# Audio tower: the masks behind two top-64 searches move from VectorE to GpSimd, with new orders of the work

## What was changed

`select` goes. `take_top` writes the 64th value of its tiles into a buffer of its own (`cuts`), and GpSimd, which had no stage 4, masks tile by tile: a comparison that writes `mask` and a product. There is one `mask` buffer. The order strings of all five engines are new.

```diff
-POOL_ORDER = ("2132313331112113211")
+POOL_ORDER = ("21344424431333114442144113121")
...
-SP_ORDER = ("1121212111111124")
+SP_ORDER = ("1112211211111124")
...
+        def pool_stage4(pool, b):
+
+            def keep_top(j, t, ready, done):
+                pool.wait_ge(ready.s, ready(b, t + 1))
+                if j or t:
+                    before = G["sel3"](b, t) if j and t else G["sel1"](b, TILES if j else t)
+                    pool.wait_ge((G["sel3"] if j and t else G["sel1"]).s, before)
+                n = j * TILES + t
+                nc.gpsimd.tensor_tensor(ticks_keep[:, n:n + 1], zero1[:, 0, :], zero1[:, 0, :], ALU.add)
+                nc.gpsimd.tensor_scalar(mask[:], a1[:, t, :], cuts[j][:, t:t + 1], None, ALU.is_ge).then_inc(G["masked"].s, 1)
+                pool.wait_ge(G["masked"].s, G["masked"](b, n + 1))
+                nc.gpsimd.tensor_tensor(a1[:, t, :], a1[:, t, :], mask[:], ALU.mult).then_inc(done.s, 1)
+
+            for t in range(TILES):
+                if t:
+                    yield
+                keep_top(0, t, G["cut1"], G["sel1"])
+            for t in range(TILES):
+                yield
+                keep_top(1, t, G["cut3"], G["sel3"])
...
-            run(pool, POOL_ORDER, pool_stage1, pool_stage2, pool_stage3, idle)
+            run(pool, POOL_ORDER, pool_stage1, pool_stage2, pool_stage3, pool_stage4)
...
-                nc.vector.tensor_reduce(m8[:, 0:n, 7], either, AX.X, ALU.max)
-
-            def select(tiles, done):
-
-                for i, t in enumerate(tiles):
-                    if i == 0:
-
-                        link(nc.vector.memset(tick[:], 0.0))
-                    nc.vector.scalar_tensor_tensor(a1[:, t, :], a1[:, t, :], m8[:, i, 7:8], a1[:, t, :], ALU.is_ge, ALU.mult).then_inc(done.s, 1)
-
-                yield
-                dve.wait_ge(done.s, done(b, tiles[-1] + 1))
+                nc.vector.tensor_reduce(cut[:, tiles[0]:tiles[-1] + 1], either, AX.X, ALU.max).then_inc(ready.s, n)
...
-                yield from take_top(tiles, a1, K1, places(TILES - 2))
-                yield from select(tiles, G["sel1"])
+                yield from take_top(tiles, a1, K1, places(TILES - 2), cuts[0], G["cut1"])
+                yield
+                dve.wait_ge(G["cut1"].s, G["cut1"](b, tiles[-1] + 1))
...
-                yield from take_top(tiles, a1, K3, places(0))
-                yield from select(tiles, G["sel3"])
+                yield from take_top(tiles, a1, K3, places(0), cuts[1], G["cut3"])
+                yield
+                dve.wait_ge(G["cut3"].s, G["cut3"](b, tiles[-1] + 1))
```

More of the change, by code:

```diff
@@ L89 @@
     attT_ps=2, h3_done=2, u4_done=1, u4T_ps=2, u4T_sb=2,
-    h3_kept=1, a1_ps=5, a1_sb=5, sel1=5, s1T_ps=5, s1T_sb=5, a2_ps=5, a2_sb=5, cut2=2, marks=2, e2=2, sel2=5,
-    wT_ps=5, wT_sb=5, agg_ps=5, agg_sb=5, a3_ps=5, a3_sb=5, sel3=5, oT_ps=5, oT_sb=5, fin_ps=5, out_sb=5, out_dma=32,
-)
[L97 to L101, removed]
-POOL_ORDER = ("2132313331112113211")
-SP_ORDER = ("1121212111111124")
+    h3_kept=1, masked=10, a1_ps=5, a1_sb=5, cut1=5, sel1=5, s1T_ps=5, s1T_sb=5, a2_ps=5, a2_sb=5, cut2=2, marks=2, e2=2, sel2=5,
+    wT_ps=5, wT_sb=5, agg_ps=5, agg_sb=5, a3_ps=5, a3_sb=5, cut3=5, sel3=5, oT_ps=5, oT_sb=5, fin_ps=5, out_sb=5, out_dma=32,
+)
+PE_ORDER = ("44444112214111131121111111114111311131443131344141331411124224222212211121112111111112411112131311112212"
+            "1312112211141122231231212141141341414114141421121414122111411232212124224141441444434444")
+ACT_ORDER = ("44441121211411111431111112111113411311141334341144331111422222221114222111411111211312423431224122122212"
+             "2244413424413441442424142122142211222421214344444443142444")
+DVE_ORDER = ("44423144241412114442444414444443144444144411111131443144444443411111141113114141444444444444444114")
+POOL_ORDER = ("21344424431333114442144113121")
+SP_ORDER = ("1112211211111124")
 def merged(order, *stages):
@@ L177, in audio_tower @@
         tick = sb("tick", [P, 1])
+        cuts = [sb(f"cuts{i}", [P, TILES]) for i in range(2)]
+        mask = sb("mask", [P, NI])
+        ticks_keep = sb("ticks_keep", [P, 2 * TILES])
         tock = sb("tock", [P, 1])
@@ L1227, in places, with take_top @@
                 return [work[:, 0, :], work[:, 1, :], a2[:, spare:spare + 2, :].rearrange("p t n -> p (t n)")]
-            def take_top(tiles, src, k, work):
+            def take_top(tiles, src, k, work, cut, ready):
                 n = len(tiles)
```

## The computation

```python
input_acts = gelu(x @ input_patterns.T)                  # 512 per token
top_in_acts, top_in_idx = top_k(input_acts, 64)
input_repr = zeros(512).at[top_in_idx].set(top_in_acts)  # the rest is zero
process_acts = gelu(input_repr @ process_input_weights.T)
top_p_acts, top_p_idx = top_k(process_acts, 128)         # 128 of 256
agg_value = softmax(top_p_acts) @ process_values[top_p_idx]
output_acts = gelu(agg_value @ output_input_weights.T)   # 512 per token
top_o_acts, top_o_idx = top_k(output_acts, 64)
out = top_o_acts @ output_patterns[top_o_idx]
```

## Baseline

| | before |
|---|---|
| median of 3 runs | 7675.18 us (7674.58 to 7679.4) |
| profiled execution, its span | 7672.59 us, 7670.8 us |
| TensorE busy (matmuls) | 5844.5 us, 76% |
| VectorE busy | 6554.5 us, 85% |
| ScalarE busy | 3692.4 us, 48% |
| GpSimd busy | 2724.0 us, 36% |
| the mask, line 1261, on VectorE | 320 times, median 747 ns |
| TensorE waits for it, line 809 and line 772 | 103.2 us, 48.8 us |

### One profiled run, no edit

How to read it: one execution, slowest core, us unless ns; L and a number is a source line. 1 busy time by engine, 2 the same in 40 slices (tenths; PEclk the granted TensorE clock), 3 DMA queues, 4 the chain that set the end, 5 groups by cost and what they waited for, 6 DMA issues and landing times.

```text
span 7670.8 us, 119476 instructions
## 1 busy us (share of the span) xinstructions
PE 5844.5 (76%) x34088; PEld 4677.4 (61%) x34088; DVE 6554.5 (85%) x25420; ACT 3692.4 (48%) x8286; POOL 2724.0 (36%) x3000
## 2 busy tenths in 40 slices
PE   6777887777887777788777788877778877777643
PEld 4656666666666666666666666666667666666422
DVE  2258998899898899989888989898989988998887
ACT  2435555544555554455554455554455555445321
POOL 2243333434333433333343433343333334343210
PEclk8888998888998888899888899888889988889765
DMA  2322222222222222222222222222222222222200
GB/s 70 97 76 75 88 85 74 65 74 69 88 84 81 72 70 72 74 89 84 74 65 74 69 88 84 80 73 70 71 75 87 86 73 66 74 69 87 72 2 4
DMA packets 342773, 562.02 MB, mean 73 GB/s; under 512 B 33728, under 2 KB 261792, under 8 KB 341664
## 3 DMA queue, kind: packets, MB, share of 16 engines
q10 hardware_dynamic: 152576, 357.68, 14.7%
q1 hardware_dynamic: 168992, 153.83, 7.3%
q0 software_dynamic: 20480, 41.98, 1.9%
HBM read 484.63 MB, written 68.74 MB: 72 GB/s over the span
## 4 chain that ended last, share of the span: by engine, by line
PE 44%; DVE 30%; ACT 12%; issue 6%; POOL 4%; ACTq 4%; DMA 0%; POOLq 0%; SPq 0%; DVEq 0%
DVE sorted L1245 10%; PE pS L560 10%; DVE work L1248 8%; PE pA L722 4%; PE pM L669 4%; PE pA L734 4%; PE pM L680 3%; DVE a L1248 2%; PE pS L541 2%; PE pS L594 2%; ACT lg L983 2%; DVE work L1236 2%; PE pD L780 2%; DVE work L1235 2%; ACTq L350 2%
## 5 line engine op out<-in xcount | busy, mean ns | idle before, releaser
L1245 DVE MAX8 sorted<-work 128x8 f32<-128x256 f32 x3072 | 1121.8, 414 | 7.4
L1248 DVE MATCH_REPLACE8 work<-sorted,work 128x256 f32<-128x256 f32 x2560 | 1026.5, 410 | 0.0
L560 PE MATMUL pS<-u_fm,wconv_s 128*128 128x315 f32 x3072 | 930.1, 452 | 1.6
L935 ACT ACTIVATE hid<-pM,expert 128x128 f32<-128x128 f32 x2176 | 622.4, 370 | 458.0 <-PE pM L669 456.0
L382 POOL TENSOR_TENSOR rstd<-vare,mhalf 128x5 f32<-128x5 f32 x160 | 188.9, 1181 | 1836.0 <-DVE vare L1081 1836.0
L669 PE MATMUL pM<-turned,expert 128*128 128x128 f32 x4352 | 598.5, 280 | 254.7 <-ACT turned L948 250.6
L472 POOL TENSOR_TENSOR lg<-lg,red 128x640 f32<-128x640 f32 x256 | 385.5, 1541 | 1090.3 <-DVE red L1206 1090.3
L560 PEld LDWEIGHTS pS<-u_fm,wconv_s 128*128 128x128 f32 x3072 | 601.4, 202 | 242.0 <-issue 38.1
L669 PEld LDWEIGHTS pM<-turned,expert 128*128 128x128 f32 x4352 | 534.9, 191 | 344.1 <-issue 322.6
L1283 DVE MATCH_REPLACE8 work<-sorted,work 128x128 f32<-128x128 f32 x2240 | 591.5, 276 | 0.0
L680 PE MATMUL pM<-expert,hid 128*128 128x128 f32 x4352 | 574.8, 275 | 0.0
(11 more groups left out here) (262 smaller groups left out, 14952.0 us busy)
## 6 DMA issues: line engine op xcount, KB each, us to landing
expert<-in_experts ACTq DMA_DIRECT2D x544, 578.0 KB, 4.0
ab<-decay_rows SPq DMA_DIRECT2D x384, 230.7 KB
rows<-routed_rows SPq DMA_DIRECT2D x128, 256.0 KB, 4.5
answer_rows<-turned ACTq DMA_DIRECT2D x256, 128.0 KB, 3.9
x_sb<-in_x SPq DMA_DIRECT2D x32, 256.0 KB
out<-hk SPq DMA_DIRECT2D x32, 256.0 KB
routed_rows<-un,slot POOLq DMA_INDIRECT x320, 2.3
rows<-answer_rows,slot POOLq DMA_INDIRECT x320, 2.6
```

What stands on the lines that cost most here:

```text
L560: last = nc.tensor.matmul(pS[:, 512 * (n % 3):512 * (n % 3) + HQ], wt, tap(d, i, half * HQ, HQ), start=(j == 0), stop=(j == len(blocks) - 1))
L935: last = nc.scalar.activation(hid[:, i % 2, j, :], pM[:, at:at + P], ACT.Gelu, bias=b1_of(i, j))
L1245: link(nc.vector.max(top, left), len(lists) - 1)
L1248: link(nc.vector.match_replace(left, top, left, GONE), n - 1)
```

## Measured

Slower: a run takes 3.1% more time than it did.

The kernel after takes 7914.06 us (median of 8 runs, 7908.14 to 7919.11), that of before beside it 7676.28 us (7674.45 to 7679.4). The ratio is 1.0309, with a 95% interval of 1.0297 to 1.032: it is slower by 238 us, or 7.4 us for each of the 32 batches. The profiled execution took 7918.88 us and its span is 7917.0 us.

A forecast was written before the change was run, and what follows sets the result against it. The prediction took VectorE to set most of the pace, busy 208.09 of 230 us. 235 us off VectorE, minus 55 at TensorE's transposes, minus 65 for the first search and GpSimd's queue, leaves 115 us gained: 7560 us, between 7465 and 7690.

The forecast's parts named there:

- up to 235 us come off VectorE: On VectorE: ten masks of about 0.71 us and four memsets leave each pass, 7.3 us, at most 235 us over 32 passes.
- What is taken off VectorE was counted as time off the pass: VectorE, busy 208.09 of 230 us, sets most of the pace, so its 7.3 us per pass count as at most 235 us.
- GpSimd's cost: On GpSimd: ten pairs of comparison and product, 2.1 to 2.9 us each, add 25 us per pass to 145 us idle.
- 1.7 us per pass, 55 us in all: At the end of the last search, TensorE's transposes wait about 2.5 us instead of 0.76 us, giving back 55 us.
- the danger, a mask stuck behind gathers: In GpSimd's queue: a mask behind gathers or ahead of normalisations makes TensorE wait; order, not busy time, is the risk.
- 65 us for GpSimd's queue and the first search together: Behind the first search and in GpSimd's queue: perhaps as much again as the 55 us, entered as 65 us lost.
- strongest rival: GpSimd holds masks back some 5 us in both searches, costing 320 against 235 us gained: about 7760 us; chance of slower 0.18.
- The orders were taken as neutral: Order strings of all five engines: the forecast's sum has no term for a cost of the new strings by themselves.

## Afterwards

### Why the prediction was wrong

The forecast was 7560 us with a range of 7465 to 7690, 115 us faster; measured were 7914.06 us, 238 us or 3.1% slower.

**The main cause.** The change puts 3.2 us per tile into GpSimd's queue at the end of a pass, where that engine then works through for 34.4 us and sets the pace: VectorE waits 15.66 us for it there instead of 4.09 us. The change also takes along orders of the work that cost time of their own. With the new orders and all masks still on VectorE the kernel took 7812.09 us, 136.5 us more than before. With the second search's masks on GpSimd as well, it took 7917.13 us, 105 us more again. With the first search's masks alone on GpSimd it took 7807.87 us, no more than the orders alone. Taking only the comparison of the second search's masks out of the changed kernel gave 173 us back, with VectorE's busy time no lower (6488.2 against 6444.9 us). The split depends on the way it is walked: with the masks on GpSimd in the old orders the kernel took 8293.66 us, so with GpSimd's string as placed there the old orders bear the masks worse than the new ones, although the new ones cost time without them.

**That up to 235 us come off VectorE was the first step that failed.** The masks did go, 225.0 us and some 8 us of their memsets, but VectorE's busy time fell by 109.6 us only. The rest came back in other instructions: eight products of the windowed attention per batch went from 206.6 to 254.5 us in all, a sum over 80 columns from 0.24 to 1.03 us each (25.4 us in all), and several smaller ones. One such product took up to 1.90 us, where none took over 0.89 us before. The prediction had no term for this. With the first search's masks alone on GpSimd, VectorE's busy time did not fall at all (6527.7 to 6534.5 us against the new orders alone), and neither did the kernel's.

**What is taken off VectorE was counted as time off the pass.** That took its busy share for the limit. VectorE was busy 208 of 230 us, but at the end of a pass it stands idle and other engines set the pace. There it sits 15.66 us for GpSimd's sum after the change, against 4.09 us before, and 468.4 us over the span against 158.3. That growth of 310 us is more than the masks took on VectorE in all.

**GpSimd's cost was somewhat too low.** 2.1 to 2.9 us for the pair were forecast, 2.99 us measured (1638 and 1353 ns), and 0.23 us for the small sum. Ten masks are 32.2 us per batch, not 25. The product was sized from a row of 640 columns at 1313 ns, taken for a product; it is a sum of a tile and a single zero. Sums of two whole tiles took 1543 and 1597 ns in the same trace, which scales to 1.23 to 1.28 us for 512 columns, an estimate nearer to the 1.35 us measured.

**That 1.7 us per pass, 55 us in all, are given back at TensorE's transposes behind the second search was the term most wrongly sized.** It counted a mask that starts when its cut, the 64th value, is ready. The cut of the fourth tile was ready at 4236.9, the mask began at 4243.2, behind gathers and a power, and TensorE's transposes at 4246.41: 9.5 us from cut to transposes, where it was 0.9 us before and some 2.5 us were forecast. Over the span TensorE's waits for these masks grew from 103.2 to 253.9 us, those for the first search's from 48.8 to 63.2 us. The prediction did name the danger, a mask stuck behind gathers, but the sum allowed 65 us for GpSimd's queue and the first search together. Its strongest rival put some 5 us on the chain in both searches and ended at 7760 us; by these waits, 4.7 us more per pass in the second search and 0.5 us in the first, it held for the second search only.

**The orders were taken as neutral.** In the run with the orders alone, one short piece of VectorE (adding epsilon to the sums of squares) stands behind the second search instead of within it. GpSimd's power waited 8.72 us for it and VectorE 8.13 us for what follows. With that piece five places earlier, the loss fell from 136.5 to 34.4 us. The remaining 34 us were not traced. The two costs are not a plain sum: in the whole change GpSimd waited for that piece only once, 7.7 us, since its queue was longer than the piece was late. The whole change with the piece moved was not timed.

### What to carry to other kernels

Before work goes to an engine with much idle time, lay its timeline beside the place where the result is needed: GpSimd was 36% busy before, and yet with the masks it had no gap left in the 34 us that counted. A string of orders that was tuned together with a change is a change of its own, and is timed by itself. A gain on VectorE is counted only after asking which of its instructions will run beside GpSimd's, those with two inputs above all.

### What the runs showed of the hardware

VectorE and GpSimd hold each other up, by kind of instruction. In the kernel after, VectorE's lines beside a mask read (timeline):

```profile
4072.22 0.20 DVE L1209 SCALAR_TENSOR_TENSOR lgt<-tally,pM 128x40 f32<-128x40 f32 x1
4072.45 1.08 DVE L1210 TENSOR_TENSOR lgt<-lgt 128x80 f32<-128x80 f32 x1
4073.57 0.24 DVE L1211 TENSOR_REDUCE slot_f<-lgt 128x10 f32<-128x80 f32 x1
4073.84 0.61 DVE L1212 CAST slot<-slot_f 128x10 int32<-128x10 f32 x1
```

and GpSimd's:

```profile
4072.17 1.26 POOL L507 TENSOR_TENSOR a<-a,mask 128x512 f32<-128x512 f32 x1
4073.58 0.19 POOL L504 TENSOR_TENSOR ticks_keep<-zero 128x1 f32<-128x1 f32 x1
4073.75 1.56 POOL L505 TENSOR_SCALAR mask<-a,cuts 128x512 f32<-128x512 f32 x1
```

The sum of 80 columns, 0.24 us before, begins during GpSimd's product and ends at 4073.53, just behind the product's end at 4073.43. The reduction after it, and the one with an operand in PSUM (`pM`) ahead of it, are as short as ever. The cast at 4073.84 took 0.61 us instead of 0.17 us, but ended within the comparison. The instruction that finds the eight largest of 256 columns in a search is not slowed: its largest group takes 413 ns after and 414 ns before. GpSimd is held up too: with the first search's masks alone there, a comparison at 4047.12, beside VectorE's eight products, took 2.20 us, the one at 4043.35, ahead of them, 1.56 us.

GpSimd's product and its comparison do not act alike. In the kernel after, the same instruction of VectorE, with two inputs of 256 columns (line 1259), took 1.17 us at 4458.32, during a product, and 0.41 us at 4459.75, during a comparison. The step behind it took 0.82 us, so a comparison is not always without effect. The Trainium skill, page "SBUF — State Buffer", section "Who interferes with whom", says that a VectorE instruction with two inputs in SBUF contends with a GpSimd instruction that reads SBUF, over shared ports that are an exclusive lock. For the product the trace agrees, with 1.08 us where 0.24 us were needed; for the comparison, which also reads its tile from SBUF, it does not, with the 0.41 us.

TensorE's clock added a little at the same place. While the last two tiles are transposed, from 4246 to 4256, the granted clock is 0.50 (1.2 GHz of 2.4), and four transposes take 1.09 us; before, from 4121 to 4127, it is 1.00 (2.4 GHz), and they take 0.63 us. Ahead of these transposes TensorE had paused 4.37 us for GpSimd's mask, before the change 1.47 us for VectorE's. The pause did not bring the clock down: after the change it fell from 1.00 to 0.50 at 4224 and stayed there to 4256, and before it fell in the same way at 4104 but was back at 1.00 from 4118, ahead of the fourth tile. That the longer pause kept it low is a reading of these rows and was not tested. Over the whole span the mean granted clock went from 0.866 to 0.838. What this makes of the loss was not separated; the lower clock alone does not set it, as the new orders with the one piece moved ran at 0.850 and lost 34 us, and those with the first search's masks on GpSimd ran at 0.848 and lost 132 us.
